# Token lists of the expert blocks by products on TensorE, and rows fetched by indirect transfers

**Trace summary.** The page is one execution under the profiler, slowest core; times in us unless marked ns, Lnnn a source line. Parts: engine busy times, 40 slices in busy tenths (PEclk is TensorE's granted clock), DMA queues, the critical chain, the costliest instruction groups (busy, mean ns, idle before and its releaser), DMA issues. The chain is left out here.

```text
span 2336.3 us, 67514 instructions
## 1 busy us (share of the span) xinstructions
PE 2173.7 (93%) x22534; PEld 1604.5 (69%) x22534; DVE 1744.5 (75%) x3644; ACT 1694.1 (73%) x5994; POOL 1414.8 (61%) x1410
## 2 busy tenths in 40 slices
PE   5697999999498999999999999898999999999999
PEld 3695666665398688864788864575788864788863
DVE  3595888886386888974899974685899874889964
ACT  3354888886244899983899982534899983899982
POOL 4574777774575688870688860331688860788860
PEclk7798899999699999999999999999999999999999
DMA  6111000000113100000000000000000000000000
GB/s 242 45 49 48 2 0 0 0 1 6 49 48 102 35 9 9 7 3 5 9 8 8 9 1 0 2 0 5 9 7 9 9 1 5 9 9 7 9 1 36
DMA packets 34266, 47.46 MB, mean 20 GB/s; under 512 B 6384, under 2 KB 27760, under 8 KB 33744
## 3 DMA queue, kind: packets, MB, share of 16 engines
q1 hardware_dynamic: 29584, 36.38, 5.3%
q0 software_dynamic: 4544, 9.35, 1.3%
HBM read 24.38 MB, written 12.96 MB: 16 GB/s over the span
## 5 line engine op out<-in xcount | busy, mean ns | idle before, releaser
L279 POOL TENSOR_TENSOR space<-space 128x512 f32<-128x512 f32 x256 | 325.4, 1271 | 281.3 <-DVE space L382 280.9
L274 POOL TENSOR_TENSOR space<-space 128x512 f32<-128x512 f32 x256 | 267.5, 1045 | 128.8 <-ACT space L315 128.2
L329 ACT ACTIVATE space<-psum,space 128x128 f32<-128x128 f32 x1024 | 337.1, 386 | 2.6 <-DVE space L373 2.6
L176 PE MATMUL psum<-big,space 128*128 128x256 f32 x1024 | 267.3, 384 | 7.7 <-issue 4.5
L1010 POOL TENSOR_TENSOR space<-space 128x256 f32<-128x256 f32 (+1 forms) x256 | 221.3, 886 | 85.2 <-DVE space L1112 83.1
L268 POOL TENSOR_TENSOR space<-space 128x512 f32<-128x512 f32 x256 | 266.5, 1041 | 7.9 <-DVE space L353 7.0
L373 DVE TENSOR_REDUCE space<-psum 128x4 f32<-128x512 f32 x256 | 177.0, 692 | 100.9 <-PE psum L191 96.5
L1056 ACT ACTIVATE space<-psum,space 128x128 f32<-128x128 f32 (+1 forms) x512 | 210.2, 443 | 1.7 <-DVE space L1105 1.7
L329 ACT ACTIVATION_READ_ACCUMULATOR space<-psum,space 128x1 f32 x1024 | 202.0, 197 | 0.0
L176 PEld LDWEIGHTS psum<-big,space 128*128 128x128 f32 x1024 | 175.1, 191 | 29.9 <-issue 16.5
L208 PE MATMUL psum<-space 64*64 64x128 f32 (+2 forms) x4096 | 174.9, 275 | 7.0 <-ACT space L300 7.0
(11 more groups left out here) (189 smaller groups left out, 5411.4 us busy)
## 6 DMA issues: line engine op xcount, KB each, us to landing
big<-early SPq DMA_DIRECT2D x1, 6944.0 KB
space<-sorted_x SPq DMA_DIRECT2D x78, 64.5 KB
z<-token_y SPq DMA_DIRECT2D x16, 256.0 KB, 5.6
space<-z SPq DMA_DIRECT2D x64, 64.0 KB, 1.9
space<-z SPq DMA_DIRECT2D x64, 63.8 KB, 2.0
big<-late SPq DMA_DIRECT2D x1, 3114.0 KB, 13.8
x<-x_t SPq DMA_DIRECT2D x4, 512.0 KB, 5.5
x_final<-x SPq DMA_DIRECT2D x8, 256.0 KB, 2.0
```

Of the source, the lines that this page charges most:

```text
L176: ins = mm(qk_ps[:, t * T:(t + 1) * T].rearrange("p (n c) -> p n c", n=2), hT[:, k, t * P:(t + 1) * P], wq[:, 0:2, j, :], start=(t == 0), ...
L274: pool.tensor_tensor(x, x, rn[:, (j - 1) % 2, :].unsqueeze(2).to_broadcast([P, 8, LD]), ALU.mult).then_inc(scaled, 1)
L279: pool.tensor_tensor(t3[:, j % 2, :], t1[:, j % 2, :], t2[:, j % 2, :], ALU.add).then_inc(summed, 1)
L329: ins = act.activation(pr[:, j % 2, h, t * P:(t + 1) * P], s_ps[h][:, t * P:(t + 1) * P], ACT.Exp, bias=nm[:, j % 2, h, t:t + 1], accum_ou ...
```

**Old kernel.**

- time, median of 3: 2336.36 us
- the profiled execution's own time: 2338.1 us
- its span: 2336.3 us
- TensorE, VectorE, ScalarE, GpSimd busy in the span: 93%, 75%, 73%, 61%
- TensorE busy from 650 to 745 us (blocks of turn 2): 92.40 of 95 us
- VectorE, ScalarE, GpSimd busy there: 81.86, 47.63, 67.75 us
- granted clock there; from 610 to 620 us: 1.00; 0.50 of full speed
- turn 1: the last scatter ahead of the experts issued; first transpose of a block: 63.84; 78.30 us
- GpSimd's indirect transfers ahead of the experts, turn 2: one every 1.27 us, 0.96 us each

**Task.**

```python
logits = jnp.einsum('bsd,de->bse', x, router_w) + router_b
top1 = jnp.argmax(jax.nn.softmax(logits, axis=-1), axis=-1)
for i in range(8):
    h = jnp.einsum('bsd,df->bsf', x, w1[i]) + b1[i]          # 128 -> 1024
    a, g = jnp.split(h, 2, axis=-1)
    y = jnp.einsum('bsh,hd->bsd', a * jax.nn.sigmoid(g), w2[i]) + b2[i]
    out = out + jnp.where((top1 == i)[..., None], y, 0.0)
```

**Change tried.** The rows are no longer scattered by expert. The normed tokens are stored in order (`rows`), and for each of the 39 blocks a list of 128 token numbers is made: for each tile, GpSimd builds a matrix that holds the token's number at its row within its block, VectorE one that marks its block, and TensorE multiplies the two and sums over the 32 tiles. The blocks' rows are then fetched by indirect transfers that GpSimd issues, and the results are scattered by the same lists. The copy of the up weights moves from GpSimd to ScalarE.

```diff
 def norm_and_route(...)
-        for e in range(EX):
-            at = sp.value_load(stop[0:1, e:e + 1], min_val=0, max_val=EX * REGION)
-            sp.dma_start(g.sorted_x[ds(at, P), :], g.spare_rows[:, e, :]).then_inc(g.spared, 16)
+        rows = g.rows.rearrange("(p t) c -> p t c", t=TILES)
+        for u in range(U):
+            sp.wait_ge(xt_ready, S0 + u + 1)
+            sp.dma_start(rows[:, PER * u:PER * (u + 1), :], xt[:, PER * u:PER * (u + 1), :]).then_inc(g.rows_stored, 16)
...
     def tensor(pe):
...
+                if n == LAST:
+                    pe.wait_ge(taken_ready, G0 + LAST + 1)
+                    mm(count_ps, g.ones, taken[:, LAST + 1, :], start=True, stop=True, skip_group_check=True).then_inc(count_ready, 1)
...
-        mm(rank_ps[:, 0, :], g.ones, taken[:, len(GROUPS), :], start=True, stop=True, skip_group_check=True).then_inc(stop_ps, 1)
+        for t in range(TILES):
+            if t % CHUNK == 0:
+                pe.wait_ge(in_block_ready, ONE * (TILES // CHUNK) + t // CHUNK + 1)
+            pe.wait_ge(row_ready, ONE * TILES + t + 1)
+            ins = mm(id_ps, in_row[:, t, :], in_block[:, t, :], start=(t == 0), stop=(t == TILES - 1), skip_group_check=True)
+        ins.then_inc(ids_ps, 1)
...
     def vector(dve):
...
+            link(dve.tensor_copy(whole_i[:, t0:t1], pos[:, t0:t1]))
+            link(dve.tensor_scalar(whole_i[:, t0:t1], whole_i[:, t0:t1], 7, None, ALU.arith_shift_right))
+            link(dve.tensor_copy(whole[:, t0:t1], whole_i[:, t0:t1]))
+            dve.scalar_tensor_tensor(low[:, t0:t1], whole[:, t0:t1], -float(P), pos[:, t0:t1], ALU.mult, ALU.add).then_inc(low_ready, 1)
...
+        def first_blocks():
...
+        link(dve.tensor_tensor(high[:, :], high[:, :], whole[:, :], ALU.add))
+        for t in range(0, TILES, CHUNK):
+            dve.tensor_tensor(in_block[:, t:t + CHUNK, :], g.block_of.unsqueeze(1).to_broadcast([P, CHUNK, BLOCKS]),
+                              high[:, t:t + CHUNK].unsqueeze(2).to_broadcast([P, CHUNK, BLOCKS]), ALU.is_equal).then_inc(in_block_ready, 1)
...
+        dve.wait_ge(ids_ps, ONE + 1)
+        dve.tensor_scalar(g.ids[:, :], id_ps, -1.0, 0.0, ALU.add, ALU.max).then_inc(ids_ready, 1)
...
     def gpsimd(pool):
...
-                pool.indirect_dma_start(out=g.sorted_x, out_offset=bass.IndirectOffsetOnAxis(ap=g.place[:, t:t + 1], axis=0),
-                                        in_=xt[:, t, :], in_offset=None).then_inc(g.sent, 16)
+                pool.tensor_scalar(in_row[:, t, :], g.row_in_block, low[:, t:t + 1], g.id_of[:, t:t + 1], ALU.is_equal, ALU.mult).then_inc(row_ready, 1)
 
 def experts(...)
-    def sync(sp):
-        prev.there(sp, 0)
-        sp.wait_ge(g.sent, 16 * TILES * turn)
...
-            sp.dma_start(xb[:, s % DEEP, :], g.sorted_x[ds(at, P), :]).then_inc(xb_ready[s % DEEP], 16)
     def gpsimd(pool):
-        for s in range(BLOCKS + 4):
+        listed(pool)
+        pool.wait_ge(g.rows_stored, 16 * U * turn)
+        for s in range(BLOCKS + LAG):          # LAG = 7
             if s < BLOCKS:
-                e = expert_of(pool, s)
-                if s >= 2:
-                    pool.wait_ge(y_ready, S0 + s - 1)
-                pool.tensor_copy(w_up[s % 2], g.l0_w1[:, ds(e * UP, UP)]).then_inc(up_staged, 1)
...
+                if s >= DEEP:
+                    pool.wait_ge(xT_ps, S0 + s - DEEP + 1)
+                pool.indirect_dma_start(out=xb[:, s % DEEP, :], out_offset=None, in_=g.rows,
+                                        in_offset=bass.IndirectOffsetOnAxis(ap=g.ids[:, s:s + 1], axis=0)).then_inc(xb_ready[s % DEEP], 16)
-            u = s - 4
+            u = s - LAG
...
     def scalar(act):
+        prev.there(act, 0)
         for s in range(BLOCKS + 1):
             if s < BLOCKS:
+                e = expert_of(act, s)
+                if s >= 2:
+                    act.wait_ge(y_ready, S0 + s - 1)
+                act.activation(w_up[s % 2], g.l0_w1[:, ds(e * UP, UP)], ACT.Copy).then_inc(up_staged, 1)
                 act.wait_ge(xT_ps, S0 + s + 1)
...
                 act.activation(xT[:, s % 2, :], g.bank[0][:, 0:P], ACT.Copy).then_inc(xT_ready, 1)
             u, m = s - 1, (s - 1) % 2
             if u >= 0:
                 act.wait_ge(g_ready, S0 + u + 1)
...
```

More of the change, by code:

```diff
@@ L460, in constants @@
     b["tri_q"] = (1 - seen.T) * MASKED
-    f["spare"] = N + np.arange(2 * EX - 1)[None] * P + np.arange(P)[:, None]
-    f["region"] = np.tile(np.arange(EX) * (REGION // P), (P, 1))
-    f["row_of"] = np.arange(P)[:, None] * TILES + np.arange(TILES)[None]
+    f["spare"] = N + 1 + np.arange(BLOCKS)[None] * P + np.arange(P)[:, None]
+    f["id_of"] = 1 + np.arange(P)[:, None] * TILES + np.arange(TILES)[None]
+    f["row_in_block"] = np.tile(np.arange(P), (P, 1))
+    f["below8"] = np.tile((np.arange(EX)[None] < np.arange(EX)[:, None]).reshape(1, -1), (P, 1))
     f["down8"] = np.tile(8.0 - np.arange(8), (P, 1))
@@ L760, in layers @@
         norm = dict(norm_sq=[4, W], norm_lnv=[2, W], norm_rstd=[4, W])
-        moe = dict(sq=[4, W], lnv=[2, W], rstd=[4, W], room=[TILES * (P + 1)])
+        moe = dict(sq=[4, W], lnv=[2, W], rstd=[4, W], room=[TILES * P])
         small = dict(hT=[T], xb=[2 * T], turn=[2 * T], qk=[2, 2 * T], qz=[2, 4, T], vm=[2, 2, 4 * (P + SD)],
@@ L775, in layers @@
         room.update(behind)
-        g.moe_ids = sb("ids", [P, BLOCKS], mybir.dt.uint32)
         def sparse(turn, begin, feed):
-            out = [norm_and_route(nc, g, of("route"), sb, turn, begin, feed)]
-            out.append(experts(nc, g, of("experts"), turn, out[-1]))
+            routed, listed, aimed = norm_and_route(nc, g, of("route"), sb, turn, begin, feed)
+            out = [routed, experts(nc, g, of("experts"), turn, routed, listed, aimed)]
             return out, collect(nc, g, of("collect"), turn, out[-1])
@@ L1372 @@
 TILES = N // P
-REGION = N + P
 BLOCKS = TILES + EX - 1
@@ L1383, in norm_and_route @@
     GROUPS = ((0, 1), (1, 2), (2, 4), (4, 6), (6, 8))
+    LAST = len(GROUPS) - 1
+    CHUNK = 8
     ends_with = {u1 - 1: n for n, (u0, u1) in enumerate(GROUPS)}
@@ L1388, in norm_and_route @@
     FED = (3, 6, 8)
-    loads, spare_rows, arrived, rest_there = begin if begin is not None else (None, None, None, nothing)
+    loads, arrived, rest_there = begin if begin is not None else (None, None, nothing)
     sq, lnv, rstd = sb("sq", [P, 4, W]), sb("lnv", [P, 2, W]), sb("rstd", [P, 4, W])
@@ L1396, in norm_and_route @@
     added = sb("added", [P, EX])
[L1397 to L1403, removed]
+    total = sb("total", [P, TILES, EX])
+    pos, low, whole, high = sb("pos", [P, TILES]), sb("low", [P, TILES]), sb("whole", [P, TILES]), sb("high", [P, TILES])
+    whole_i, full_i = sb("whole_i", [P, TILES], I32), sb("full_i", [P, EX], I32)
+    full, below = sb("full", [P, EX]), sb("below", [P, EX, EX])
+    begins, ends = sb("begins", [P, EX]), sb("ends", [P, EX])
+    owner, owned = sb("owner", [P, BLOCKS, EX]), sb("owned", [P, BLOCKS])
+    in_block = sb("in_block", [P, TILES, BLOCKS])
+    empty = sb("empty", [P, BLOCKS])
+    xt = g.moe_room[:, 0:TILES * P].rearrange("p (t c) -> p t c", c=P)
+    in_row = g.hn[:, :].rearrange("p (t r) -> p t r", r=P)
     names = ("c_ready", "sq_ready", "var_ready", "ln_ready", "r_ready", "normed_ready", "xt_ps", "xt_ready", "logits_ready", "logged",
-             "onehot_ready", "taken_ready", "rank_ready", "rank_read", "place_ready", "stop_ps", "stop_ready", "id_ready", "step", "table_ready")
+             "onehot_ready", "taken_ready", "rank_ready", "rank_read", "low_ready", "row_ready", "count_ready", "in_block_ready", "ids_ps",
+             "step", "table_ready", "ids_ready", "targets_ready")
     (c_ready, sq_ready, var_ready, ln_ready, r_ready, normed_ready, xt_ps, xt_ready, logits_ready, logged,
-     onehot_ready, taken_ready, rank_ready, rank_read, place_ready, stop_ps, stop_ready, id_ready, step, table_ready) = (sem(x) for x in names)
+     onehot_ready, taken_ready, rank_ready, rank_read, low_ready, row_ready, count_ready, in_block_ready, ids_ps,
+     step, table_ready, ids_ready, targets_ready) = (sem(x) for x in names)
     cb, vb = g.bank[0:NB], g.bank[NB:NB + 2]
     lg_ps, rank_ps = (g.bank[k][:, 0:MOST * EX].rearrange("p (t e) -> p t e", e=EX) for k in (5, 6))
+    count_ps, id_ps = g.bank[5][:, 0:EX], g.bank[5][:, 0:BLOCKS]
     xt_bank = g.bank[7]
@@ L1417, in sync @@
             loads(sp)
-        sp.wait_ge(stop_ready, ONE + 1)
-        for e in range(EX):
-            at = sp.value_load(stop[0:1, e:e + 1], min_val=0, max_val=EX * REGION)
-            sp.dma_start(g.sorted_x[ds(at, P), :], g.spare_rows[:, e, :]).then_inc(g.spared, 16)
-        sp.wait_ge(g.spared, 16 * (EX * turn + 1))
+        rows = g.rows.rearrange("(p t) c -> p t c", t=TILES)
+        for u in range(U):
+            sp.wait_ge(xt_ready, S0 + u + 1)
+            sp.dma_start(rows[:, PER * u:PER * (u + 1), :], xt[:, PER * u:PER * (u + 1), :]).then_inc(g.rows_stored, 16)
```

(143 more changed lines are left out.)

**Predicted.** TensorE bounds the expert blocks at 2.79 us before; after the change a ScalarE-VectorE loop of 3.75 us does. Blocks cost 75 us, savings ahead give back 22: +53 us, stated as 2388 us, range 2350 to 2425 us.

**Effect.** New time over old: 1.0126, so slower.

The changed kernel takes 2365.04 us (median of 4 runs, 2360.62 to 2366.90) against 2336.64 us before: a ratio of 1.0126, 95% interval 1.0111 to 1.0140, so 28 us slower. The forecast was 2388 us, within a range of 2350 to 2425.

The account below looks back on a forecast made before the run.

Parts of the forecast that it names:

- one ring per block: Expert blocks: weight copy, transpose copy, sigmoids on ScalarE and y on VectorE loop in 3.75 us, 0.96 above 2.79; costs 75 us.
- signals: In the loop of ScalarE and VectorE in the expert blocks: about 0.15 us a block.
- The 1.05 us for the weight copy: ScalarE's copy of the up weights, 1,032 columns, estimated from 624 ns for 512 columns.
- The savings ahead of the blocks: Scatters and their landing go ahead of the experts: 8 us saved in turn 2, about 14 in turn 1, together 22.
- The id products: Ahead of the experts: 64 passes in 11 us, at the 0.215 us of a logit pass, faster once the clock is up.
- GpSimd's two indirect transfers: Expert blocks: two per block, about 1.27 us apart each, fit in the 3.75 us loop.
- the forecast's strongest way to the other side: Blocks: VectorE and ScalarE overlap, TensorE stays the limit at 2.79 us, 30 us saved: 2306 us; faster in all 0.13.
- the clock, named as a danger: Expert blocks: if TensorE's gaps between blocks lower its granted clock, the time becomes worse still; no size given.
- The chances: Whole kernel: faster 0.13, same 0.07, slower 0.80.

**Why the prediction was right on the direction, and too high.**

**The main cause is the move of the weight copy to ScalarE with two buffers.** The forecast said that weight copy, transpose copy and sigmoids on ScalarE and the products y on VectorE would form one ring per block. They do: a block every 3.55 us against 2.79 before, which cost 55.3 us over both turns, while 29.8 us came back elsewhere. With this move alone in the kernel before, the time rose by 58 us (2389.12 against 2330.95), and its blocks took 147.86 and 147.48 us against 147.79 and 147.38 in the changed kernel. With a third weight buffer in the kernel before, the copy still on ScalarE, blocks came every 2.79 us again and the time was 2334.6 against 2339.28 us on the chip of that run. So it is the wait for y two blocks back, not ScalarE's added work, that costs.

**The term that missed: the ring was estimated at 3.75 us, and 75 us in all; it is 3.55 us, and the blocks cost 55.3 us.** The forecast added whole durations, 1.05 + 0.28 for the two copies. ScalarE starts an instruction before the one ahead of it has ended: weight copy to transpose copy 0.97 us, transpose copy to sigmoids 0.16 us, together 1.13 us in place of 1.33. The other parts held: sigmoids 1.14, products 1.13, signals 0.12 + 0.03 us. The 1.05 us for the weight copy held too (1.07), but it doesn't follow from the one row beside it: 0.624 us for 512 columns gives 1.26 us in proportion, and together with 0.28 us for 128 columns an estimate of 1.09. Of the 19.7 us between 75 and 55.3, 0.20 us on each of 78 blocks is 15.6; a turn has 38 distances between its 39 transposes, and the first blocks of a turn have other distances, which is the rest. The Trainium skill, page ScalarE: Activation LUTs, section What ACT_TABLE_LOAD costs, states 186 ns + 0.833 ns per column for an activation without pointer operands, and that "Back-to-back ACTIVATEs overlap by ≈ 93 ns". By it the copy of 1032 columns would take an estimated 1046 ns; the trace has 1065. The trace agrees on the overlap: 1.07 - 0.97 = 0.10 and 0.26 - 0.16 = 0.10 us.

**The savings ahead of the blocks, forecast at 22 us, were 20.5 us where they were looked for.** The first block came 14.0 us earlier in turn 1 (14 forecast; 12.5 of it behind the last logits, 1.5 in the routing ahead of them), and the stretch between last logits and first block was 6.5 us shorter in turn 2 (8 forecast). The id products, the 64 passes on TensorE that make the lists, took 13.9 us and not 11: TensorE ran them at 0.217 us a pass from first to last, the speed of the logits at the low clock, on which the forecast had set a discount. The granted clock was 0.50 (1.2 GHz) in all that stretch, as this answer of the profile after shows (same columns as for the blocks above):

```profile
620.00:628.00 8.00, 8.00 (x39) 8.00 (x39) 0.00 (x0) 0.00 (x0) 1.72 (x3) 0.50 0.00 0
```

Eight logit passes took 1.72 us at 0.50 and 0.96 us at 1.00; by these rows I estimate that the products would have been about 6 us shorter in each turn at 1.00. Another 9.3 us came from stretches that the forecast didn't price. Of these, 2.7 us lie in turn 2's routing, where before the change VectorE and ScalarE stood for 1.1 to 3.5 us at a time while GpSimd scattered (timeline before, "remote" as releaser):

```profile
586.42 0.23 DVE L1529 TENSOR_TENSOR route_logit<-psum,wt 128x64 f32<-128x64 f32 x1 [3.54 <-remote]
...
587.12 0.60 ACT L1505 ACTIVATE space<-psum 128x512 f32<-128x512 f32 x1 [3.11 <-remote]
```

After the change there are none in the routing. The traces of all seven kernels agree: from the first to the last logit pass of turn 2 it is 25.6 to 25.9 us in the three that scatter in the routing and 22.7 to 23.0 us in the four that don't. The rest, 2.9 us ahead of turn 2's routing and 3.7 us behind its blocks, is in code that the change leaves alone, and no run tells its cause; it is near the spread of the runs (6 us after).

**GpSimd's two indirect transfers fit, as forecast, but only into 3.55 us.** In the changed kernel with three buffers, where blocks could run at 2.79 us, 8 to 10 stops of 0.3 to 2.1 us a turn made them 130.76 and 132.44 us, and the kernel took 2336.2 us, no faster than before (2330.95). The same three buffers with direct fetches and one indirect transfer a block had no stop. So the forecast's strongest way to the other side, 2306 us with TensorE as the limit and the savings in full, didn't come even with the ring broken. That the stops come with the changed kernel's transfers on GpSimd and not with ScalarE's load is shown; how they hold up the other engines is open. And the clock, named as a danger, stayed at 1.00 in the blocks once it had risen.

**The chances were too sure of the size.** The forecast gave slower 0.80 and the same 0.07. The kernel is slower by clearly more than its interval, but by 1.26%; where less than 2% counts as the same, it is the same. The forecast time was itself only 2.2% above the time before, and its range began at 0.6%, so 0.07 did not fit the range beside it. Two of its sums are off by up to 1 us: 31.6 - 23 is 8.6 and not 8, and 2336 + 53 is 2389 and not 2388.

**Leaving the copy on GpSimd is no way out.** With it put back the changed kernel took 2538.49 us, and with the scatter four blocks behind the gather 2463.07 us, since gather, copy and scatter then wait in one order for each other and for y. Both had two weight buffers; with three no run was made.

**What to carry to other kernels.**

Before moving work to an engine with idle time, follow the waits of the moved instruction and of what now stands behind it in that engine's order: if one lap goes through two engines and is longer than a block's work on the busiest engine, its length is the block time, however idle both are. Here one more buffer turned the lap back into plain load. When adding up a lap on ScalarE, take start-to-start distances and not durations.

**What the runs showed of the hardware.**

- VectorE's copy of the down weights, 128x640 from SBUF to SBUF, took 1107 ns on average in turn 1's blocks while GpSimd copied beside it, and 494 ns with that copy on ScalarE. Its groups, 80 to 190 us, of before and then of after:

```profile
L1740 DVE COPY z<-big 128x640 f32 x38 | 42.1, 1107 | 6.1 <-DVE space L1734 6.1
```

```profile
L1757 DVE COPY z<-big 128x640 f32 x31 | 15.3, 494 | 4.8 <-DVE space L1751 4.8
```

  The Trainium skill, page SBUF — State Buffer, section SBUF: two separate sides, says that VectorE in a two-port mode and GpSimd exclude each other on one pair of ports for a whole instruction. The trace fits it: before the change GpSimd's copy ran from 122.89 to 123.93 us and VectorE's from 123.13 to 124.28, while without that copy beside it it needs 0.49 us. In which mode VectorE's copy ran no trace shows.
- Gathers and scatters that GpSimd issued one after another (0.30 us between them) went with stops of about 2 us on ScalarE, and of up to 2.6 us on VectorE, without a named releaser; 39 scatters alone, one per 2.79 us, with none. In the kernel before, the routing's scatters, one per 1.27 us, went with such waits of 1.1 to 7.0 us too. The mechanism is not shown.
- TensorE's granted clock stayed at 0.50 through 13.9 us of unbroken id products in either turn (8.00 of 8 us busy from 620 to 628 us), and rose within the first blocks behind them (0.71 from 636 to 640 us, 1.00 from 640 us on).
- GpSimd takes 0.83 us for a 128x128 tensor_scalar with two scalars from a table (26.3 us for 32), nearly as long as the 0.96 us of an indirect transfer.
